# Two-layer linear and softmax attention on 8 cores: bias rows by a broadcast load, norms on VectorE, layer 0's attention on 64x64 tiles

### What does this kernel compute?

```python
# layer 0
xn = layernorm(x) * norm_scale + norm_bias
q, k, v = xn @ Wq + bq, xn @ Wk + bk, xn @ Wv + bv     # 16 heads of 16
k = where(mask, -inf, k); v = where(mask, 0, v)
q = softmax(q, over the 16 channels of a head)
k = softmax(k, over the 64 tokens)
attn = einsum('bhse,bhsd->bhed', k, v)                 # 16x16 per head
y = einsum('bhtd,bhed->bhte', q, attn)
scale, shift = split(silu(emb) @ film_emb_W + film_emb_b)
h = (layernorm(y) * s + b) * (1 + scale) + shift
x = x + silu(h) @ film_out_W + film_out_b
# layer 1: the same frame; the attention is softmax(q k^T + mask) v
```

### Which lines change?

Four things change. The bias rows come by two loads that repeat them over all partitions (`partition_broadcast`), so the rows product, its copy and `ones_row` go; the loads of x are split in three. All four norms are applied by VectorE, and GpSimd works out no shift any more. Layer 0's attention works on groups of four heads: 64x64 products, written so that channel group g lies in partitions 64g to 64g+63; one masked copy per tile where there were two, and one sum column per head; `y0` takes two banks. The channels of layer 0 behind the attention come out in another order, which the host answers by permuting `film_emb_W`, `film_out_W` and the norm's vectors (`by_quads`). Last, `START`, `BANK` and `FILL` are new throughout (302 steps for 304).

```diff
-AB = P + HH
+QUAD = HH // HALVES
+AB = DH + 1
...
 FILL = {
-    "rows": (3,),
-    "k0": (8, 0, 0, 0),
-    "x_t0": (0, 3, 0, 0),
-    "qv0": (2, 0, 0, 0),
-    "y_t0": (0, 4, 11, 0),
-    "out0": (2, 15, 0, 2),
-    "y1": (2, 0, 0, 0),
-    "out1": (8, 2, 6, 4),
+    "k0": (5, 0, 0, 0),
+    "x_t0": (0, 5, 0, 0),
+    "y0": (0, 0, 0, 4),
+    "y_t0": (0, 0, 17, 0),
+    "out0": (3, 0, 2, 0),
+    "x_t1": (9, 0, 0, 0),
+    "probs_t": (0, 0, 2, 0),
+    "y_t1": (0, 0, 18, 0),
+    "out1": (0, 0, 0, 5),
 }
...
+        def y0_heads(t):
+
+            at = BANK["y0"][t]
+            return psum[:, at:at + 2, 0:HH * AB].rearrange("p g (m c) -> p g m c", c=AB)
...
             sp.dma_start(x_all[:, 0, :], x[:, 0, :]).then_inc(x_in[0], 16)
             sp.dma_start(cols[:, :], columns).then_inc(columns_in, 16)
-            sp.dma_start(x_all[:, 1:TILES, :], x[:, 1:TILES, :]).then_inc(x_in[1], 16)
+            sp.dma_start(x_all[:, 1, :], x[:, 1, :]).then_inc(x_in[1], 16)
+            sp.dma_start(x_all[:, 2:TILES, :], x[:, 2:TILES, :]).then_inc(x_in[2], 16)
...
-                for _ in turn(step, start["rows"]):
-                    take("rows", 0, rows_ready, ROW_BANKS)
-                    keep_warm("rows", 0)
-                    pe.wait_ge(rows_in, 16)
-                    for n in range(0, len(ROWS), 2):
-                        part = row_bc[0:1, n:min(n + 2, len(ROWS)), :].rearrange("o r d -> o (r d)")
-                        mm = pe.matmul(psum[:, BANK["rows"][0] + n // 2, 0:part.shape[1]], ones_row[:, :], part, start=True, stop=True)
-                    mm.then_inc(rows_ps, 1)
...
                 for t in turn(step, start["att0"]):
+
+                    take("att0", t, att0_ready, 2)
+                    keep_warm("att0", t)
                     pe.wait_ge(v0_ready, t + 1)
                     pe.wait_ge(qk_t_ready, t + 1)
-                    for s in range(SEQ):
-                        take(f"att0_{s}", t, att0_ready)
-                        for half in range(HALVES):
-                            r, c = slice(T * s, T * s + T), slice(half * P, (half + 1) * P)
-                            mm = pe.matmul(bank(f"att0_{s}", t)[:, c], v0[r, t, c], k0_tok[r, t, c], start=True, stop=True)
+                    for half in range(HALVES):
+                        for g in range(2):
+                            for s in range(SEQ):
+                                r, c = slice(T * s, T * s + T), slice(half * P + T * g, half * P + T * g + T)
+                                mm = pe.matmul(psum[T * g:T * g + T, BANK["att0"][t] + s, half * T:(half + 1) * T], v0[r, t, c], k0_tok[r, t, c],
+                                               start=True, stop=True)
                     mm.then_inc(att0_ps, 1)
                 for t in turn(step, start["y0"]):
-                    take("y0", t, y0_ready)
+                    take("y0", t, y0_ready, 2)
...
-                    for s in range(SEQ):
-                        r = slice(T * s, T * s + T)
-                        for half in range(HALVES):
-                            mm = pe.matmul(bank("y0", t)[r, half * AB:(half + 1) * AB], q_t0[:, t, half, r], att0[:, t, half, s, :],
-                                           start=True, stop=True)
+                    for half in range(HALVES):
+                        for g in range(2):
+                            for s in range(SEQ):
+                                d, r = slice(T * g, T * g + T), slice(T * s, T * s + T)
+                                mm = pe.matmul(y0_heads(t)[r, g, half * QUAD:(half + 1) * QUAD, :], q_t0[d, t, half, r],
+                                               att0[d, t, s, half * QUAD:(half + 1) * QUAD, :], start=True, stop=True)
...
-                for t in turn(step, start["z_norm"]):
-                    dve.wait_ge(rstd_done["z"], t + 1)
-                    dve.tensor_scalar(xn[:, t, :], x_all[:, t, :], mv["z"][:, t, 0:1], rstd["z"][:, t, :], ALU.subtract, ALU.mult
-                                      ).then_inc(norm_done["z"], 1)
+                for s, dst, src in (("z", xn, x_all), ("b", yn, y0), ("c", xn, x_all), ("e", yn, y1)):
+                    for t in turn(step, start[f"{s}_norm"]):
+                        dve.wait_ge(rstd_done[s], t + 1)
+                        dve.tensor_scalar(dst[:, t, :], src[:, t, :], mv[s][:, t, 0:1], rstd[s][:, t, :], ALU.subtract, ALU.mult
+                                          ).then_inc(norm_done[s], 1)
...
-                    for s in range(SEQ):
-                        ins = dve.tensor_tensor(att0[:, t, :, s, 0:P], bank(f"att0_{s}", t)[:, 0:D].rearrange("p (h c) -> p h c", c=P),
-                                                block_mask[:, :].unsqueeze(1).to_broadcast([P, HALVES, P]), ALU.mult)
-                    ins.then_inc(att0_ready, 1)
+                    at = BANK["att0"][t]
+                    dve.tensor_tensor(att0[:, t, :, :, 0:DH], psum[:, at:at + 2, 0:P].rearrange("p s (m c) -> p s m c", c=DH),
+                                      quad_mask[:, :, :].unsqueeze(1).to_broadcast([P, SEQ, HH, DH]), ALU.mult).then_inc(att0_ready, 1)
...
-            act.dma_start(row_bc[0:1, :, :], rows.unsqueeze(0)).then_inc(rows_in, 16)
             act.dma_start(wk[0][:, :, :], wk0).then_inc(wk_in[0], 16)
             act.dma_start(wqv[0][:, :, :], wqv0).then_inc(wqv_in[0], 16)
+            act.dma_start(row_bc[:, 0:2, :], rows[0:2, :].partition_broadcast(P)).then_inc(rows_in, 16)
             act.dma_start(wo[0][:, :, :], wo0).then_inc(wo_in[0], 16)
+            act.dma_start(row_bc[:, 2:4, :], rows[2:4, :].partition_broadcast(P)).then_inc(out_rows_in, 16)
...
-                for s, dst, src in (("b", yn, y0), ("c", xn, x_all)):
-                    for t in turn(step, start[f"{s}_norm"]):
-                        act.wait_ge(shift_done[s], t + 1)
-                        act.activation(dst[:, t, :], src[:, t, :], ACT.Identity, bias=shift[s][:, t, :], scale=rstd[s][:, t, :]
-                                       ).then_inc(norm_done[s], 1)
```

More of the change, by code:

```diff
@@ L45 @@
 ROWS = {"bq0": 0, "bv0": 1, "bo0": 2, "bo1": 3}
-ROW_BANKS = (len(ROWS) + 1) // 2
 START = {
     "pe": dict(
[L52 to L68, removed]
-        film_t1=(125,),
[L70 to L74, removed]
+        x_t0=(6, 17, 29, 42),
@@ new lines @@
+        k0=(11, 25, 41, 61),
+        qv0=(21, 30, 43, 62),
+        cond=(80,),
+        qk_t=(63, 72, 79, 100),
+        att0=(88, 92, 97, 111),
+        y0=(98, 99, 104, 122),
+        film0=(94,),
+        film_t0=(105,),
+        y_t0=(124, 130, 140, 153),
+        out0=(145, 147, 157, 170),
+        x_t1=(167, 174, 187, 199),
+        k1=(176, 184, 197, 212),
+        q1=(177, 192, 198, 214),
+        film1=(112,),
+        scores=(191, 207, 219, 234),
+        film_t1=(125,),
+        v1=(222, 226, 231, 248),
@@ L75 @@
+        probs_t=(209, 225, 245, 253),
+        y1=(236, 240, 258, 266),
+        y_t1=(265, 271, 282, 289),
+        out1=(287, 290, 295, 300),
     ),
     "dve": dict(
[L77 to L112, removed]
+        b_norm=(121, 127, 137, 151),
+        c_norm=(165, 172, 183, 189),
+        z_stats=(2, 10, 15, 18),
+        mask0=(1,),
@@ new lines @@
+        z_norm=(4, 14, 27, 38),
+        cond_silu=(23,),
+        k0_max=(13, 35, 55, 73),
+        k0_shift=(22, 39, 60, 77),
+        k0_rec=(34, 51, 70, 84),
+        q0=(44, 50, 66, 81),
+        q0_max=(48, 53, 68, 82),
+        cond=(90,),
+        v0=(46, 57, 74, 86),
+        mask1=(28,),
+        att0=(93, 96, 102, 118),
+        y0_rec=(103, 106, 123, 131),
+        y0=(107, 109, 126, 136),
+        b_stats=(110, 113, 129, 138),
+        b_mv=(114, 117, 132, 146),
+        film0=(115,),
@@ new lines @@
+        silu0=(142, 144, 154, 166),
+        x1=(150, 156, 163, 178),
+        c_stats=(152, 159, 168, 181),
+        c_mv=(158, 161, 173, 182),
+        k1=(186, 194, 205, 220),
+        scores0_max=(200, 213, 227, 241),
+        scores0=(203, 217, 229, 243),
+        film1=(133,),
+        scores1_max=(196, 210, 224, 239),
+        scores1=(202, 216, 232, 242),
+        v1=(228, 235, 238, 257),
+        y1_rec=(246, 249, 264, 272),
+        y1=(250, 251, 267, 274),
+        e_stats=(254, 255, 270, 277),
@@ L113 @@
+        e_mv=(256, 260, 273, 278),
+        e_norm=(262, 269, 279, 288),
+        silu1=(284, 285, 294, 298),
+        out=(291, 296, 299, 301),
     ),
     "act": dict(
[L115 to L133, removed]
+        x_t0=(9, 19, 36, 54),
+        cond=(16,),
+        k0_e=(24, 45, 64, 78),
+        q0_e=(58, 69, 76, 95),
+        qk_t=(83, 87, 91, 108),
+        film_row0=(101,),
+        film0=(128, 135, 143, 155),
+        tanh0=(139, 141, 149, 162),
@@ L134 @@
+        x_t1=(171, 180, 195, 208),
+        q1=(188, 201, 211, 223),
+        film_row1=(119,),
+        probs0=(206, 221, 233, 247),
+        probs1=(204, 218, 237, 244),
+        probs_t=(215, 230, 252, 261),
+        film1=(268, 275, 286, 293),
+        tanh1=(281, 283, 292, 297),
     ),
```

(104 more changed lines are left out.)

17 lines of the change are left out of this document (6 added, 11 removed).

### What does the profiler show before the change?

How to read it: one execution, slowest core, us unless ns; L and a number is a source line. 1 busy time by engine, 2 the same in 40 slices (tenths; PEclk the granted TensorE clock), 3 DMA queues, 4 the chain that set the end, 5 groups by cost and what they waited for, 6 DMA issues and landing times.

```text
span 83.9 us, 2416 instructions; the slowest of 8 cores (81.0 to 83.9 us)
## 1 busy us (share of the span) xinstructions
PE 76.3 (91%) x924; PEld 57.9 (69%) x924; DVE 54.5 (65%) x165; ACT 47.0 (56%) x139; POOL 31.1 (37%) x91
## 2 busy tenths in 40 slices
PE   4999979999999999998897799999989999989750
PEld 4993359565385985397676597999878899876530
DVE  1330704998975779784225984799994997787340
ACT  0510350972749940359994829568768091897800
POOL 5480079759842600369006389500000003343000
PEclk9999999999999999999659999999999999999999
DMA  0888899992000000000000000000000000000221
GB/s 16 170 184 292 225 308 320 379 317 94 2 13 5 0 0 0 8 0 0 0 0 0 0 0 0 8 0 0 8 0 8 0 8 0 0 8 25 100 65 63
DMA packets 2687, 5.51 MB, mean 66 GB/s; under 512 B 746, under 2 KB 1514, under 8 KB 2420
## 3 DMA queue, kind: packets, MB, share of 16 engines
q1 hardware_dynamic: 2240, 4.31, 16.4%
q10 hardware_dynamic: 436, 1.05, 4.5%
HBM read 4.83 MB, written 0.52 MB: 64 GB/s over the span
## 4 chain that ended last, share of the span: by engine, by line
PE 79%; ACT 10%; DVE 6%; issue 1%; ACTq 0%
PE psum L376 17%; PE psum L384 15%; PE psum L370 7%; PE psum L411 5%; PE psum L575 5%; PE psum L527 5%; ACT h L923 5%; PE psum L428 4%; PE psum L559 4%; PE psum L472 3%; PE psum L483 3%; PE psum L395 2%; DVE h_silu L616 2%; PE psum L548 2%; PE psum L404 2%; PE psum L366 2%
## 5 line engine op out<-in xcount | busy, mean ns | idle before, releaser
L376 PE MATMUL psum<-wo_sb,h_silu 128*128 128x256 f32 x32 | 9.7, 436 | 2.0 <-DVE h_silu L616 2.0
L923 ACT ACTIVATE h<-psum,film 128x64 f32<-128x64 f32 x32 | 10.2, 415 | 0.8 <-PE psum L370 0.7
L384 PE MATMUL psum<-x_t,wk_sb 128*128 128x128 f32 x64 | 9.9, 302 | 0.0
L384 PEld LDWEIGHTS psum<-x_t,wk_sb 128*128 128x128 f32 x64 | 8.7, 208 | 0.8 <-issue 0.4
L914 ACT ACTIVATE x_t<-psum,cols 128x128 f32<-128x128 f32 x16 | 6.3, 457 | 4.1 <-PE psum L370 4.1
L376 PEld LDWEIGHTS psum<-wo_sb,h_silu 128*128 128x128 f32 x32 | 6.0, 206 | 3.7 <-DVE h_silu L616 3.1
L376 PE MATMUL psum<-wqv_sb,x_t 128*128 128x512 f32 x16 | 8.3, 653 | 0.0
L366 PE MATMUL psum<-ones_bf 99*128 99x128 bf16 x72 | 7.7, 249 | 0.4 <-ACT probs_t L994 0.4
L835 POOL TENSOR_TENSOR e_var<-e_mv,eps_col 128x1 f32<-128x1 f32 x4 | 0.8, 190 | 19.4 <-DVE e_mv L795 19.4
L366 PEld LDWEIGHTS psum<-ones_bf 99*128 99x128 bf16 x72 | 6.3, 115 | 1.4 <-ACT probs_t L994 0.6
L994 ACT COPY probs_t<-psum 128x512 f32<-128x512 f32 x8 | 4.2, 595 | 5.1 <-PE psum L559 5.1
(11 more groups left out here) (121 smaller groups left out, 169.3 us busy)
## 6 DMA issues: line engine op xcount, KB each, us to landing
film_w_sb<-in_film_w SPq DMA_DIRECT2D x2, 1024.0 KB, 12.1
wqv_sb<-in_wqv ACTq DMA_DIRECT2D x1, 512.0 KB, 7.8
wqv_sb<-in_wqv SPq DMA_DIRECT2D x1, 512.0 KB, 11.4
out<-x_all SPq DMA_DIRECT2D x4, 128.0 KB, 1.9
x_all<-in_x SPq DMA_DIRECT2D x1, 384.0 KB, 6.7
wk_sb<-in_wk ACTq DMA_DIRECT2D x1, 256.0 KB, 6.6
wo_sb<-in_wo ACTq DMA_DIRECT2D x1, 256.0 KB, 8.6
wk_sb<-in_wk SPq DMA_DIRECT2D x1, 256.0 KB, 10.8
```

The lines of the kernel that those rows point to most:

```text
L376: mm = pe.matmul(dst, x_t[:, k, :], weights[:, k, :], start=(k == 0), stop=(k == HALVES - 1))
L384: mm = pe.matmul(dst[:, c], weights[:, k, c], x_t[:, k, :], start=(fresh and k == 0), stop=(k == HALVES - 1), skip_group_check=not fresh)
L923: ins = act.activation(h[:, t, half, T * s:T * s + T], part(half, s), ACT.Identity, bias=film[layer][:, 1, half, n:n + 1], scale=film[laye ...
```

### How long did it take before?

| | |
|---|---|
| time, 3 runs | 85.55 us median (85.22 to 85.57) |
| profiled execution | 85.66 us, span of its slowest core (core 4) 83.9 us |
| spans of cores 0 to 7 | 81.3, 81.7, 83.5, 81.4, 83.9, 81.0, 81.8, 81.4 us |
| granted clock, the same | 0.95, 0.952, 0.994, 0.951, 0.98, 0.951, 0.952, 0.952 |
| busy on core 4 | TensorE 76.3, VectorE 54.5, ScalarE 47.0, GpSimd 31.1 us |
| VectorE in 22 to 28 and 28 to 34 us | 4.62 and 4.87 us of 6 |
| bias rows product (L428) in the chain | 3.72 us on core 4 and core 2, 1.92 us on core 0 |
| loads issued by ScalarE's queue, core 4 | wk0 at 1.62 us; wqv0 at 2.04 us, landing 7.8 us later |
| first K product in the chain of core 4 | 11.66 us |

### What was predicted before the run?

The prediction took TensorE to bound the kernel almost end to end, 76.3 us busy of an 83.9 us span. It summed 85.5 - 2.7 - 1.4 - 1.1 + 0.5 = 80.8 us, range 78.6 to 83.4.

### What happened to the run time?

Change in run time: -2.8%.

The changed kernel takes 83.16 us, the median of 4 runs (82.65 to 83.32), where the kernel before takes 85.55 us: a ratio of 0.972, with a 95% interval of 0.966 to 0.978. Measured again beside the experiments it took 82.55 us against 85.63 us, a ratio of 0.962 (0.958 to 0.965). The medians take in all executions; the ratios leave out those in which the cores of a die were some per cent slower at a lower granted clock. The profiled execution took 82.65 us and its slowest core, core 3, has a span of 80.9 us.

The account below looks back on a forecast made before the run.

Parts of the forecast that it names:

- the two terms counted as zero: Layer 1 under the new instruction order, and last addition to end of span: no change forecast for either, 0 us.
- Start: Kernel start: rows product and copy go, first K product waits only for its weights; at most 3.4 us off, 2.7 counted.
- Attention: Layer 0's attention: 64x64 products save about 1.3 us on each of two product groups, 2.6 in all; 1.4 counted.
- VectorE would take over as the limit: Layer 0's attention: VectorE, 80% busy, partly becomes the limit, so 1.4 us is counted of TensorE's 2.6.
- Norms: Chain at 38 to 50 us: norms on VectorE without GpSimd's shift save 0.4 us a tile, perhaps three steps, 1.1 us.
- given back by VectorE: VectorE gains 8 x 0.406 = 3.2 us of norm work, which costs about 0.5 us of the gain.
- The new order counted as zero: Whole kernel: the new order of instructions was counted as bringing 0 us.
- End of the kernel counted as zero: Last addition to end of span: no term in the sum, 0 us change in the forecast.
- The way to the other side: Start: TensorE idles 5.7 to 8.2 us, clock rises later, costing 5 to 6 us, giving 86.5 us; chance of slower 0.04.

### Why was the prediction right in direction and range, and too high in its gain?

The forecast was 80.8 us with a range of 78.6 to 83.4. The kernel takes 83.16 us against 85.55, so the direction held, and the range by 0.24 us, and the gain is half of the 4.7 us that were summed. **The main cause of the gain** is layer 0's attention on 64x64 products. The stretch from its first V*K product to the first h took 9.64 us on all eight cores and takes 7.37 to 7.41 us on seven of them now. With the old 128x128 attention put back alone this stretch took 9.25 us again, and the kernel 85.3 us where the changed kernel took 82.55 beside it. The second part is layer 1, 1.3 us shorter on every core, for which nothing was forecast.

**The missing half** has four parts: a start that gained 1.2 us and not 2.7, 1.3 us lost at the end of the kernel, a norm stage that hardly shortened, and a drop of TensorE's clock that cost the slowest core 1.5 us. Against them stand 0.85 us that the attention gained beyond what was counted, and the 1.3 us of layer 1. That the sum came out within the range is in part luck: the two terms counted as zero, layer 1 and the end, are 1.3 us each with opposite signs.

- **Start: 2.7 us forecast; 1.2 us kept on the slowest core, 0.9 us on the median one.** That the product and its copy go, and that the weights are then there, was right: the first K product moved from 11.66 to 7.65 us. The step that failed is that this gain was carried on to the end. The forecast bounded it by the first weights alone. The two loads that repeat the rows (256 KB each) share the DMA engines with small loads issued behind them: `bv_par` lands 7.1 to 12.6 us after its issue with them and 5.9 to 7.4 without them. GpSimd takes `bias_v`, which waits for it, ahead of the work that the attention needs, and sat idle until 16.8 us on several slow cores. With those steps moved later in GpSimd's order and nothing else, the kernel took 81.45 us instead of 82.55, over executions of 80.3 to 86.9 us. On other slow cores another chain ends last: tile 1 of x lands at 9.0 to 10.1 us, and the first Q and V product then runs at half the rate. No run takes that apart.
- **Attention: 2.6 us less on TensorE forecast, 1.4 counted; 1.9 us less on TensorE measured, and 2.25 us in the stage on a core without a drop of the clock.** The first sixteen V*K instructions in the chain take 0.46 us (29 ns each) where sixteen took 1.19 us. All of the attention's products take 3.0 us on core 0, twice as many as before, where they took 4.9 us. That VectorE would take over as the limit, for which 1.2 us were taken off, did not happen. On the slowest core, 3, the stage takes 8.90 us. TensorE had stood still there for 1.4 of the 6 us from 22 to 28, and the granted clock was 0.72 in 28 to 34 us, so that two film products took 1.86 us instead of 0.99:

```profile
22.00:28.00 6.00, 4.58 (x42) 3.01 (x40) 3.72 (x14) 4.66 (x24) 4.55 (x8) 1.00 0.14 49
28.00:34.00 6.00, 5.91 (x110) 3.82 (x112) 3.15 (x11) 2.05 (x6) 0.21 (x2) 0.72 0.00 1
```

These are the stretches 22 to 28 and 28 to 34 us of core 3 (busy time of TensorE, its weight loads, VectorE, ScalarE and GpSimd; granted clock; DMA share and GB/s). Core 4 stood still for as long in the same 6 us and kept its clock, so what decides it is open. The Trainium skill's page TensorEngine Tiling (Array Packing), section Available Configurations, has four tiles at 64x64. The trace agrees in direction: half the columns of 74 ns would be 37 ns, and an instruction takes 29.
- **Norms: 1.1 us less, 0.5 us given back by VectorE; 0.1 us measured in their stage.** For a single norm the cost was right: 404 ns on VectorE for 602 on ScalarE. The step that failed is the count of what lies on the chain: three such norms, and nothing else moved. The chain of the kernel before has two of them on core 0 (0.97 us together) and one on core 4. In the changed kernel the h ahead of them stands there with eight instructions and 2.48 us, where there were four and 1.29. From the first h to layer 1's first products it took 9.74 to 9.78 us on seven cores and takes 9.63 to 9.66. Core 4 took 10.67 us, but with a low clock, as its stretch from 40 to 44 us in the kernel before shows:

```profile
40.00:44.00 4.00, 3.74 (x18) 2.78 (x19) 0.85 (x2) 4.00 (x14) 0.00 (x0) 0.57 0.00 0
```

With the two norms put back on ScalarE in the new order the kernel took 85.6 us: this stretch was 11.16 to 11.18 us on seven cores, and the attention's 0.6 us longer. ScalarE has h and tanh to do there as well. So the new order depends on the norms being on VectorE; what they would bring in the old order no run shows. VectorE's 3.2 us more of work gave nothing back that shows.
- **The new order counted as zero: 1.3 us.** Layer 1's work is the same, and yet it takes 31.25 to 31.27 us on all eight cores where it took 32.5 to 32.6. It stayed so with the rows product put back and with the norms put back. With the old attention put back it took 32.7 to 35.5 us, with a pause of TensorE of 1.25 to 1.58 us that begins 1.0 to 1.2 us after the start of an instruction packet, and a lower clock after it on five cores. No run tries the old order with the new parts, so what in the order does it is open.
- **End of the kernel counted as zero: 1.3 us lost.** From the last addition to the end the kernel before needs 2.2 to 2.4 us, the changed one 3.4 to 3.8 us on all cores. One packet of the instruction queue, 1.4 us long on core 3, now starts half a microsecond after the last store's issue, and the span ends 1.6 us after the packet on every core. With one of the other stores left out, the stretch stayed at 3.1 to 3.6 us. With eight more small matmuls on TensorE, which bring the packet ahead of the store, it was 2.2 to 2.5 us. The Trainium skill's page Runtime: NRT & Kernel Launch, section Instruction fetch mechanics, says that an engine's sequencer loads its instructions in blocks of 16 KiB through a DMA queue of its own, and that the cost of crossing a block is "mostly hidden". The size agrees (0.13 MB in 8 packets); hidden it is not here, and the measurement decides.
- **The way to the other side** was a low clock from an idle TensorE at the start, for 5 to 6 us. It occurred in part, for 1.7 us and not for 5: on core 7 of the changed kernel TensorE is busy for 1.7 of the 4 us from 8 to 12, the granted clock is 0.50 from 10 to 16 us, and the first Q and V product takes 3.41 us instead of 1.72. For the rows product of the kernel before, from which the prediction read the lower level, the profile's row of core 4 shows a granted clock of 1.00; there the level is argued from the doubled duration alone.

### What carries over to other kernels?

A load that replaces a product costs what it delays: look up what else is in flight, which small loads are issued behind it, and which engine waits for those ahead of its urgent work. On several cores the slowest one counts, so compare landing times core by core and keep waits for late, unurgent loads at the back of an engine's order. Take a stage's gain from cores without a drop of the clock: the two slowest cores alone would have given the attention 0.7 us instead of 2.25, and the norms 1.0 us instead of 0.1. When instructions are added or taken away, look at the last 3 us of the trace for an instruction packet beside the last store, and for a pause of TensorE that waits for nothing right behind such a packet.

### What was not expected of the hardware?

- A load of instructions of 16 KB occupies one DMA engine for 0.9 to 1.5 us in the changed kernel, and a 128 KB store that it meets lands in 3.0 to 3.4 us instead of 1.9. Eight more small matmuls on TensorE, or the seven more that came with the rows product, were enough to part them.
- With the old attention put back, TensorE paused for 1.25 to 1.58 us at the same instruction on all eight cores, and went on 1.3 to 1.5 us after the end of an instruction packet.
- A 4 KB load took 6.3 to 7.6 us to land with 0.5 MB less in flight and 6.9 to 11.1 us with it. The delay differed by core and by execution: the late cores were 1, 3 and 7 in one profile of the changed kernel and 0, 4 and 6 in the next.
- On TensorE, 64x64 products with 64 columns follow each other at 29 ns, and 64x128 ones with 128 columns at 74 ns: with a quarter of the work per instruction they came at 2.6 times the rate, and it paid here because half of what a wider product computes is not computed any more.
